# Norm and choice of half the groups woven into the shared expert, and a sum moved to TensorE

### What is the reference?

```python
x = x + _L0_xattn_ref(_layernorm(x), ctx_1024, ctx_1024, fside_BxSx4_0, ...)
x = x + _L0_ffn_ref(_layernorm(x), ...)

def _L0_ffn_ref(x, ...):            # 8 experts, 2 chosen, hidden width 512
    scores = jax.nn.sigmoid(xf @ gate_w + bias)
    top_scores, top_idx = jax.lax.top_k(scores, K)
    top_scores = top_scores / (jnp.sum(top_scores, axis=-1, keepdims=True) + 1e-06)
    w = jnp.zeros((T, E)).at[jnp.arange(T)[:, None], top_idx].add(top_scores)
    ...
    combined = jnp.einsum('teh,te->th', eo * 0.1, w)
    shared = (jax.nn.gelu(xf @ sw_up + sb_up, approximate=False) @ sw_down + sb_down) * 0.1
    out = (shared + combined).reshape(b, s, h)
    out = out / (jnp.max(jnp.abs(out), axis=-1, keepdims=True) + 1e-06)
```

### Which lines change?

Attention's block takes the statistics of groups 0 to 7 of x2 in its last steps and gets their reciprocal deviations and shifts; those of groups 8 to 15 come between the turned parts of groups 4 to 7. The norm, turn and logits of groups 8 to 15 go in between the steps of the shared expert for groups 0, 1, 3, 4 and 5 (WITH), and their two choices between those of groups 2 and 6 (CHOICE). The turned parts now have 12 buffers. For hidden tiles 1 and 3 of each group the bf16 part is copied from the f32 Gelu on VectorE, where ScalarE computed the Gelu twice. In the combination TensorE multiplies the shared result and both scaled results by the identity and sums them in PSUM; VectorE reads the sum there.

```diff
+            def x2_statistics(c):
+                dve.wait_ge(x2_s, (c + 1) * Q)
+                for q in range(Q):
+                    ins = dve.bn_stats(w["x2_bn"][:, c * Q + q, :], x2[:, c * Q + q, :])
+                ins.then_inc(x2_stats, 1)
+
+            def x2_mean(c):
+                dve.wait_ge(x2_stats, c + 1)
+                hold(dve, w["held_dve"])
+                for q in range(Q):
+                    ins = dve.bn_aggr(w["x2_mv"][:, c * Q + q, :], w["x2_bn"][:, c * Q + q, :])
+                ins.then_inc(x2_means, 1)
...
+                if last:
+                    x2_statistics(0)
+                    x2_statistics(1)
+                    x2_mean(0)
...
             run_pairs(dve, T, body, TAIL)
+            for c in range(2, EARLY):
+                x2_statistics(c)
+                x2_mean(c - 1)
+            x2_mean(EARLY - 1)
+            some = slice(0, EARLY * Q)
+            dve.wait_ge(x2_means, EARLY)
+            dve.tensor_scalar(w["x2_var"][:, some], w["x2_mv"][:, some, 1], LN_EPS, None, ALU.add).then_inc(x2_var, 1)
+            dve.wait_ge(x2_var, 1)
+            dve.reciprocal(w["x2_var"][:, some], w["x2_var"][:, some]).then_inc(x2_inv, 1)
             add_out(T - 1, 1)
+            dve.wait_ge(x2_rs, 1)
+            dve.scalar_tensor_tensor(w["x2_shift"][:, some], w["x2_mv"][:, some, 0], -1.0, w["x2_rs"][:, some], ALU.mult, ALU.mult).then_inc(x2_shift, 1)
 
...
             probs_out(T - 1)
+            act.wait_ge(x2_inv, 1)
+            act.activation(w["x2_rs"][:, 0:EARLY * Q], w["x2_var"][:, 0:EARLY * Q], ACT.Sqrt).then_inc(x2_rs, 1)
...
-    R = 8
-    BATCHES = ((0, 1), (1, 4), (4, 8), (8, C))
+    R, RX = 8, 12
+    WITH = {0: (8, 9), 1: (10, 11), 3: (12,), 4: (13, 14), 5: (15,)}
+    CHOICE = {2: 4, 6: 5}
...
-            def hidden_low(c):
-                for j in range(FB):
-                    dve.wait_ge(gl_s, c * FB + j + 1)
-                    dve.wait_ge(gh_s, c * FB + j + 1)
-                    dve.tensor_tensor(hidp[:, j, 1, :], hid[:, j % 2, :], hidp[:, j, 0, :], ALU.subtract).then_inc(lo_s, 1)
+            def hidden_parts(c, j):
+                i = c * FB + j
+                dve.wait_ge(gl_s, i + 1)
+                if j % 2:
+                    if c:
+                        dve.wait_ge(dn_s, (c - 1) * FB + j + 1)
+                    dve.tensor_copy(hidp[:, j, 0, :], hid[:, j % 2, :]).then_inc(hd_s, 1)
+                    dve.wait_ge(hd_s, i // 2 + 1)
+                else:
+                    dve.wait_ge(gh_s, i // 2 + 1)
+                dve.tensor_tensor(hidp[:, j, 1, :], hid[:, j % 2, :], hidp[:, j, 0, :], ALU.subtract).then_inc(lo_s, 1)
...
             def shared(c):
+                others = WITH.get(c, ())
+                k = CHOICE.get(c)
+                if k:
+                    logits_biased(k)
+                for g in others:
+                    number_rows(g)
                 if c < E:
                     expert_low(c)
-                hidden_low(c)
+                if k:
+                    choose(k, 0)
+                hidden_parts(c, 0)
+                if k:
+                    choose(k, 1)
+                    mark(k)
+                hidden_parts(c, 1)
+                for g in others[0:1]:
+                    turned_low(g)
+                hidden_parts(c, 2)
+                for g in others[1:2]:
+                    turned_low(g)
+                if k:
+                    place(k)
+                hidden_parts(c, 3)
                 if c:
                     result(c - 1)
 
-            inverse_variance(0)
             dve.memset(pad[:, :], 0.0).then_inc(pad_s, 1)
             dve.wait_ge(pad_s, 1)
             dve.memset(pad[:, P:P + 1].bitcast(I32), NOWHERE).then_inc(pad_s, 1)
...
             step(ins)
-            shift_of(0)
-            inverse_variance(1)
-            norm_and_route(0)
-            shift_of(1)
-            norm_and_route(1)
-            inverse_variance(2)
-            norm_and_route(2)
-            shift_of(2)
-            norm_and_route(3)
-            inverse_variance(3)
-            shift_of(3)
+            for k in range(3):
+                norm_and_route(k)
+            for c in range(4, EARLY):
+                number_rows(c)
+                turned_low(c)
+                for n_ in range(2):
+                    g = EARLY + 2 * (c - 4) + n_
+                    statistics(g)
+                    if g > EARLY:
+                        means(g - 1)
+            means(C - 1)
+            inverse_variance()
+            choice(3)
+            shift_of()
             expert_low(E)
-            for c in range(0, 4):
+            for c in range(C):
                 shared(c)
-            norm_and_route(4)
-            for c in range(4, 8):
-                shared(c)
-            norm_and_route(5)
-            table()
-            for c in range(8, C):
-                shared(c)
+                if c == 7:
+                    table()
             result(C - 1)
...
-                if c == 0:
+            def gelu(c, j):
+                i = c * FB + j
+                if i == 0:
                     act.wait_ge(bias_ld, 32)
-                for j in range(FB):
-                    act.wait_ge(up_s, c * FB + j + 1)
-                    if c * FB + j >= 2:
-                        act.wait_ge(lo_s, c * FB + j - 1)
-                    act.activation(hid[:, j % 2, :], ph[:, j % 2, :], ACT.Gelu, bias=w["up_bias"][:, E, j:j + 1]).then_inc(gl_s, 1)
+                act.wait_ge(up_s, i + 1)
+                if i >= 2:
+                    act.wait_ge(lo_s, i - 1)
+                act.activation(hid[:, j % 2, :], ph[:, j % 2, :], ACT.Gelu, bias=w["up_bias"][:, E, j:j + 1]).then_inc(gl_s, 1)
+                if j % 2 == 0:
                     if c:
                         act.wait_ge(dn_s, (c - 1) * FB + j + 1)
                     act.activation(hidp[:, j, 0, :], ph[:, j % 2, :], ACT.Gelu, bias=w["up_bias"][:, E, j:j + 1]).then_inc(gh_s, 1)
-
-            def deviation(b):
-                act.wait_ge(inv_s, b + 1)
...
             def shared(c):
+                others = WITH.get(c, ())
+                if c in CHOICE:
+                    sigmoids(CHOICE[c])
                 if c < E:
                     expert_high(c)
-                gelus(c)
-
-            deviation(0)
-            norm_and_route(0)
-            deviation(1)
-            norm_and_route(1)
-            norm_and_route(2)
-            deviation(2)
-            norm_and_route(3)
-            deviation(3)
+                gelu(c, 0)
+                for g in others[0:1]:
+                    normed_rows(g)
+                gelu(c, 1)
+                for g in others[0:1]:
+                    turned_out(g)
+                for g in others[1:2]:
+                    normed_rows(g)
+                gelu(c, 2)
+                for g in others[1:2]:
+                    turned_out(g)
+                gelu(c, 3)
+
+            for k in range(4):
+                norm_and_route(k)
+            act.wait_ge(inv_s, 1)
+            act.activation(rs[:, late], var[:, late], ACT.Sqrt).then_inc(rs_s, 1)
             expert_high(E)
-            for c in range(0, 4):
-                shared(c)
-            norm_and_route(4)
-            for c in range(4, 8):
-                shared(c)
-            norm_and_route(5)
-            for c in range(8, C):
+            for c in range(C):
                 shared(c)
...
             def shared(c):
+                others = WITH.get(c, ())
                 for j in range(FB):
                     shared_up(c, j)
                     if c or j >= 2:
                         shared_down(c if j >= 2 else c - 1, (j - 2) % FB)
+                    if j == 1:
+                        for g in others[0:1]:
+                            turn(g)
+                    if j == 2:
+                        for g in others[0:1]:
+                            logits(g)
+                        for g in others[1:2]:
+                            turn(g)
+                    if j == 3:
+                        for g in others[1:2]:
+                            logits(g)
+                if c in CHOICE:
+                    ranks(CHOICE[c])
 
             def norm_and_route(k):
                 turn(FIRST[k])
...
-        res, part, acc = sb("c_results", [P, W, Q, 2, P]), sb("c_scaled", [P, W, 2, Q, P]), sb("c_sum", [P, 2, Q, P])
+        res, part = sb("c_results", [P, W, Q, 2, P]), sb("c_scaled", [P, W, 2, Q, P])
+        acc = c_.enter_context(nc.psum_tensor("c_sum_psum", [P, W, Q, P], F32))
...
+        @block.tensor
+        def _(pe):
+            def body(c, v, i, first, last):
+                own = acc[:, v, :, :].rearrange("p q n -> p (q n)")
+                if not (isinstance(c, int) and c < W):
+                    pe.wait_ge(fin, c - W + 1)
+                pe.matmul(own, w["ident"][:, :], w["shared"][:, at(c, Q), :].rearrange("p q n -> p (q n)"), start=True, stop=False)
+                pe.wait_ge(first_s, c + 1)
```

(124 more changed lines are left out.)

### What did one profiled run look like?

How to read it: one execution, slowest core, us unless ns; L and a number is a source line. 1 busy time by engine, 2 the same in 40 slices (tenths; PEclk the granted TensorE clock), 3 DMA queues, 4 the chain that set the end, 5 groups by cost and what they waited for, 6 DMA issues and landing times. The chain is left out here.

```text
span 1272.5 us, 50221 instructions
## 1 busy us (share of the span) xinstructions
PE 1045.3 (82%) x18070; PEld 858.7 (67%) x18087; DVE 1015.9 (80%) x1952; ACT 861.9 (68%) x1608; POOL 696.5 (55%) x964
## 2 busy tenths in 40 slices
PE   2389999999999999999999945377697999999400
PEld 2368788878887878787878834255476888888300
DVE  6678898988888888898988745657566888888498
ACT  5467777777777777777777656397595556556273
POOL 3445555555656565655555426756671777777500
PEclk9589999999999999999999975588698999999855
DMA  3411111111111111111111052111222323332174
GB/s 106 159 47 33 35 32 33 32 34 30 34 30 34 30 34 30 34 30 34 30 34 28 16 158 67 47 34 35 74 64 66 87 83 88 85 86 68 55 216 135
DMA packets 96086, 75.91 MB, mean 60 GB/s; under 512 B 15875, under 2 KB 89604, under 8 KB 95636
## 3 DMA queue, kind: packets, MB, share of 16 engines
q1 hardware_dynamic: 87316, 58.18, 16.7%
q0 software_dynamic: 8704, 16.87, 4.3%
HBM read 47.77 MB, written 28.26 MB: 60 GB/s over the span
## 5 line engine op out<-in xcount | busy, mean ns | idle before, releaser
L300 POOL TENSOR_TENSOR logits<-logits,inverse_sums 128x512 f32<-128x512 f32 x128 | 136.2, 1085 | 183.1 <-DVE inverse_sums L516 183.1
L566 ACT ACTIVATE mapped_values<-ring_psum 128x512 f32<-128x512 f32 x256 | 152.8, 597 | 105.7 <-PE ring_psum L672 96.1
L856 POOL DMA_INDIRECT results_dram<-e_y,e_numbers x144 | 169.6, 1178 | 73.5 <-DVE e_y L827 50.0
L672 PE MATMUL ring_psum<-value_map_parts,ctxT_parts 128*64 128x512 bf16 x1536 | 178.4, 382 | 0.0
L1067 POOL DMA_INDIRECT slots_dram<-m_rows,rows_to_fill x128 | 132.3, 1034 | 77.8 <-issue 36.0
L400 DVE TENSOR_TENSOR keys_and_queries<-ring_psum,bias_cols 128x512 f32<-128x512 f32 x256 | 166.6, 684 | 7.6 <-PE ring_psum L658 7.6
L882 ACT ACTIVATE e_hidden<-e_up_psum,up_biases 128x256 f32<-128x256 f32 x288 | 112.8, 474 | 79.2 <-PE e_up_psum L920 69.7
L672 PEld LDWEIGHTS ring_psum<-value_map_parts,ctxT_parts 128*64 128x64 bf16 x1536 | 89.5, 111 | 65.1 <-issue 2.2
L493 DVE TENSOR_REDUCE row_maximum<-scores_and_gates_psum 128x8 f32<-128x512 f32 x128 | 82.5, 686 | 55.2 <-PE scores_and_gates_psum L686 55.2
L726 PE MATMUL out_psum<-mapped_values,probs_turned_sb 128*64 128x128 f32 x2048 | 125.9, 276 | 0.7 <-ACT probs_turned_sb L561 0.7
L726 PEld LDWEIGHTS out_psum<-mapped_values,probs_turned_sb 128*64 128x64 f32 x2048 | 110.5, 137 | 11.8 <-issue 10.8
(11 more groups left out here) (217 smaller groups left out, 3026.3 us busy)
## 6 DMA issues: line engine op xcount, KB each, us to landing
e_rows<-slots_dram SPq DMA_DIRECT2D x72, 129.0 KB, 2.1
c_results<-results_dram SPq DMA_DIRECT2D x16, 512.0 KB, 3.9
gate_sides_tile<-gate_sides_dram SPq DMA_DIRECT2D x256, 18.8 KB, 1.6
x_tile<-in_x SPq DMA_DIRECT2D x64, 64.0 KB, 1.8
ctxT_tile<-in_ctxT SPq DMA_DIRECT2D x64, 64.0 KB, 2.0
key_centres<-key_table_dram SPq DMA_DIRECT2D x64, 64.0 KB, 3.9
x_again<-in_x SPq DMA_DIRECT2D x64, 64.0 KB, 1.8
out<-c_out SPq DMA_DIRECT2D x16, 256.0 KB, 2.4
```

The lines of the kernel that those rows point to most:

```text
L300: pool.tensor_tensor(z[:, u, heads, :], z[:, u, heads, :], inv[:, u, heads].unsqueeze(2).to_broadcast([P, HP, S]), ALU.mult).then_inc(p_s, 1)
L566: act.activation(vp[:, n // 2, n % 2 * K4:(n % 2 + 1) * K4, :], ring[n % 3][:, :, :], ACT.Copy).then_inc(ve_s, 1)
L672: mm = pe.matmul(out, cT[:, u, cpart, toks], bmap[:, bpart, e * HP * P + n % 2 * BANK:e * HP * P + (n % 2 + 1) * BANK], start=(k == 0), st ...
L856: pool.indirect_dma_start(results, bass.IndirectOffsetOnAxis(idn[:, q, k:k + 1], 0), y[:, q, k, :], None, bounds_check=2 * T * P - 1, oob_ ...
```

### How long did it take before?

| What | before |
|---|---|
| median time of 3 runs | 1273.61 us |
| the profiled execution, its own time / its span | 1274.53 us / 1272.5 us |
| TensorE (PE) busy | 1045.3 us, 82% |
| VectorE (DVE) busy | 1015.9 us, 80% |
| ScalarE (ACT) busy | 861.9 us, 68% |
| GpSimd (POOL) busy | 696.5 us, 55% |
| shared expert's PE work, one group at granted clock 1.00 | 5.3 us |
| one matmul of 512 columns, bf16 (shared expert) | 379 ns |
| one of 128 columns, bf16 (routed experts) / f32 (attention's output) | 220 ns / 276 ns |
| eight f32 products of 8 columns: 16 matmul records where the program has 8 calls | 3.58 us |
| DMA share and rate in 1210 to 1220 us, in the combination | 0.79, 234 GB/s |

### What did the forecast say?

It took GpSimd's scatters to bound the middle and TensorE, then the DMA queues, the combination: 1273.6 - 33 (middle) + 1.5 (attention's drain) - 16 (combination) = 1226 us, range 1213 to 1240.

### What happened to the run time?

The kernel now needs 3.4% less time.

The changed kernel takes 1231.09 us, the median of four runs (1228.64 to 1231.87), beside 1273.60 before: 0.966 of the time, 95% interval 0.965 to 0.968, or 42.5 us less.

The account below looks back on a forecast made before the run.

Parts of the forecast that it names:

- The scatters as floor: Middle block: GpSimd's 128 scatters set its floor; without 27 us of waits they need 169 us from about 756.5.
- From the last scatter to the next block: Middle block's end: 2.5 us for landing after the scatters, so GpSimd ends at 928, 33 us less than 961.
- The shared expert would end near 918, with ten us to spare: Middle block: shared expert begins near 791, first eight groups take about 80 us, the rest about 47; PE ends near 918.
- The weave hides the serial blocks: Middle block: with norms and choices inside shared groups, GpSimd is never starved, where it did nothing in 850-860; 33 us less.
- Fewer Gelus: Shared expert: no term of its own, only within ScalarE's load, by which the first eight groups take about 80 us.
- Statistics in attention's drain, +1.5 us: Attention's end: the early statistics mostly fill an idle of 5.9 us on VectorE and add 1.5 us.
- The combination, 16 us: Combination: TensorE binds at about 0.87 us a call, 2.6 a group, against VectorE's 3.78 before; 16 us of 61 go.
- The way to the other side, TensorE at half clock and 1293 us: TensorE stays at half clock: middle gains nothing, a combination group costs 5.2 us, about 1293 us; slower given 0.02.

### Why was the prediction right, and which of its terms were off?

It forecast 1226 us, within 1213 to 1240; measured are 1231.1. The main cause of the 42.5 us is the middle block, where GpSimd's scatters no longer wait for their destinations (26.7 us of such waits before, 1.2 after) and the shared expert starts 19.9 us earlier (its first product at 795.88 us against 815.76): 29.5 us of the 45.6 between the two profiled executions. The combination gives the rest; with nothing but its sum put back on VectorE the kernel took 1245.95 us, 15 us more.

- **The scatters as floor: right.** It added 169 us of work without waits to a start at 756.5 and so had the last scatter end at 925.5; they started at 757.43, took 168.2 us and ended at 925.64.
- **From the last scatter to the next block: mis-sized.** It gave 2.5 us for the landing, and then compared that 928 with 961, the end of the shared expert. But the next block's first load is issued 8.7 us after the last scatter ends, and only 1.8 us after the shared expert. Measured from first load to first load, attention's end and the middle gave 963.88 - 934.34 = 29.5 us, not 33 - 1.5 = 31.5. Those are 2 of the 5 us by which the forecast was low; the other 3 are no term of its sum, but the difference between the two profiled executions (45.6 us) and the medians (42.5). With two groups of the shared expert left out the expert ended 10.9 us earlier and the load was still issued 8.70 us after the last scatter; with the last scatters held back by 6.55 us the load moved by 6.5 and the kernel took 1235.87 us. The transfer itself fills only the first of the 8.7 us: the DMA share is 0.34 from 926.00 to 926.60 and 0.00 in the 0.4 us behind it. What fills the other 7.7 (GpSimd's waits for its DMAs' counts, leaving the block) no run takes apart.
- **The shared expert would end near 918, with ten us to spare: wrong, 932.4.** It was to begin at 791, the first eight groups to take 80 us and the rest 47. Its first product came at 795.9: the fourth choice started at 786.1 and the low part of the weights stood behind it on VectorE. From there to the table of expert units it was 85 us, and 51.6 from there. That this error of 14 us cost nothing is luck: the 8.7 us, which the forecast did not have either, made the scatters just as late, and by 932.44 + 1.8 and 925.64 + 8.7 the two chains meet at 934.3.
- **The weave hides the serial blocks: right in direction, and less than its look.** In the trace of before a block of norm and choice takes 22 us and there are two. With norm and choice in blocks of their own again, and all else of the change kept, the kernel took 1236.01 us, 5 us more, and the waits for destinations were 7.0 us, against 1.2 woven and 26.7 before. The choices take VectorE wherever they stand (8.1 of 10 us in 820 to 830, TensorE busy 5.1), and what feeds GpSimd early is the faster start, not the weave. That the start gives the larger part follows by difference, and it was not tried alone: in the traces the next block's first load came 7.9 us later without the weave and 4.7 us later with both Gelus on ScalarE, which leaves, as an estimate and if the shares add, about 17 of the 29.5 us for the statistics taken early and the choices that follow one another.
- **Fewer Gelus:** with both Gelus of every hidden tile computed on ScalarE again it took 1233.46 us, about 4 us more when each is compared by its ratio to the kernel before, with intervals that just touch; in the trace the shared expert ended 4.8 us later. The prediction had it only within ScalarE's load.
- **Statistics in attention's drain, +1.5 us: right.** The middle block's first work on GpSimd moved from 744.07 to 745.46, and attention's last addition to x2 from 742.54 to 743.62.
- **The combination, 16 us: right.** It put a product at 0.87 us and a group at 2.6; the trace has 0.86 and 2.58, and the stretch lost 15.8 us. The Trainium skill, page "FP8 and Floating Point Precision", section "TensorE Precision Notes", says that a true f32 matmul passes the array four times. The trace agrees: 4 x 512 columns at the 2.4 GHz of granted clock 1.00 are 0.853 us, and 0.86 was measured. That TensorE binds there was shown by leaving one of the three products out: 1225.33 us, 5.5 less by the ratios, and 3.8 us less from the last routed result to the last output in its trace.
- **The way to the other side, TensorE at half clock and 1293 us:** in the combination only the beginning was at half clock, products of 1.9 to 2.1 us up to 1182 (granted clock 0.50 from 1170 to 1180); then it rose to 1.00 under continuous work and stayed there from 1190 to 1220. In the middle block it was 0.78 to 1.00 in every ten us from 800 to 930. With norm and choice in blocks of their own again it was 0.50 in the first of them, 825 to 845, though TensorE was busy 8.9 of the first ten us there. The 1293 us are also a little low by the forecast's own terms: 16 groups at 5.2 instead of 3.78 us, and 1.5 in attention, make about 1298. The Trainium skill, page "TensorE: Matmul & The Clock Gate", section "Part 1: The HAM clock gate (the "warmup" mystery)", says that an engine at rest runs at 1.2 GHz and that sustained activity lifts it to 2.4. The combination agrees: TensorE had done nothing for 10.4 us ahead of its first product, at 0.50, and had the full clock from 1183.6 us on, where its products had followed one another since 1178.6.

### What carries over to other kernels?

When two chains end a block, measure each up to the first instruction of the next block: their tails can differ by more than the slack that their own ends show (8.7 and 1.8 us here). A serial stretch woven into another is worth only what its engines had free; ask first whether an earlier start would already keep the slowest queue fed. A sum of three f32 tiles can go to an idle TensorE even at f32's price, if it has the full clock there (2.58 us a group here; at half clock a single product took 1.9 to 2.1) and the next limit is looked up first (here ScalarE or the DMA queues, 0.24 us a group away).

### What did the runs show of the hardware?

- Where the last scatter ends the middle block, it took 8.6 to 8.75 us from its end on GpSimd to the next block's first load in four traces, and 10.5 in the one with the sum on VectorE. There the DMA queues still moved until 930.2 us, 2.6 us behind the end of the last scatter, and not 1 us as in the changed kernel; from the last of that traffic it is 7.7 to 7.9 us in both. At the end of the routed experts the same way is shorter: 5.3 us from the last indirect DMA to the combination's first load, in all eight traces. No run here tells what makes the 8.7 and the 5.3 different.
- These indirect DMAs land 2.4 to 3.0 us (the medians of the eight traces) after their issue.
- An indirect DMA of 128 rows holds GpSimd for 0.96 us (median) and the next begins 0.30 us later. After 904 us in the changed kernel every second one takes 1.06 to 1.08 us, and each of these begins 0.2 us behind the start of one of VectorE's bf16 copies of 0.43 us (a scatter at 919.30 us, the copy at 919.12). With two groups of the shared expert left out, those behind its end (from 921.6 us on) take 0.96 again.
- With loads of 512 KB and stores of 256 KB the queues reach a share of 1.0 at 299 to 323 GB/s.
